# Issuing whole stretches of TensorE work between two value groups in four column groups

## The diff under test

A program goes through PE's order and collects the stretches that lie between two value groups and consist of steps of the listed kinds alone. Kinds that are not listed are the transposes and the float32r products of the convolutional attention (`conv_max`, `conv_exp`). In a collected stretch every product is issued as four products with 32 columns of the weights each, into the four 32-partition parts of the same PSUM tile. The order of the steps, their waits, operands and signals stay as they are. `tile(i)` only shortens slices.

```diff
+EITHER_SHAPE = {"score_tile", "max_tile", "conv_qk", "conv_v", "conv_pv", "global_qk", "local_qkv", "global_v", "fuse1", "fuse2", "ffn1", "ffn2", "logits", "ranks"}
+
+
+def by_columns(order):
+
+    chosen, run, behind = set(), [], None
+    for b, step in order:
+        if step[0] in EITHER_SHAPE:
+            run.append((b, step))
+            continue
+        columns = step[0] == "pv_group"
+        if columns and behind:
+            chosen.update(run)
+        run, behind = [], columns
+    return chosen
...
         orders, head_turns = all_steps()
+        in_columns = by_columns(orders["pe"])
...
+            def product(step, ps, n, weights, moving, start=True, stop=True):
+
+                if step not in in_columns:
+                    return mm(ps[:, n], weights, moving, start=start, stop=stop)
+                for c in range(0, P, CG):
+                    last = mm(ps[c:c + CG, n], weights[:, c:c + CG], moving, start=start, stop=stop)
+                return last
+
+            def tile(i):
+                return slice(i * P, (i + 1) * P)
...
             def conv_pv(b, i):
...
                 for j in range(NT):
-                    last = mm(ps[:, 0:C + 1], conv_prob(b, i // HT)[:, j, (i % HT) * P:(i % HT + 1) * P], cv_tok[:, j, :],
-                              start=(j == 0), stop=(j == NT - 1))
+                    last = product((b, ("conv_pv", i)), ps, slice(0, C + 1), conv_prob(b, i // HT)[:, j, tile(i % HT)],
+                                   cv_tok[:, j, :], start=(j == 0), stop=(j == NT - 1))
                 last.then_inc(full, 1)
...
-                mm(score_ps[n % 2][:, :], key_slot(b, quad)[0:KM, h, j * P:(j + 1) * P],
-                   q_stack[quad][0:KM, h, half * HN:(half + 1) * HN], start=True, stop=True).then_inc(score_full, 1)
+                product((b, ("score_tile", quad, n)), score_ps[n % 2], slice(0, HN), key_slot(b, quad)[0:KM, h, j * P:(j + 1) * P],
+                        q_stack[quad][0:KM, h, half * HN:(half + 1) * HN]).then_inc(score_full, 1)
...
             def second(b, use, h, w, count):
...
                     for k in range(2):
-                        last = mm(tail_ps[:, i * C:(i + 1) * C], hid[:, k, t * P:(t + 1) * P], w[:, k, :],
-                                  start=(k == 0), stop=(k == 1))
+                        last = product((b, use), tail_ps, tile(i), hid[:, k, tile(t)], w[:, k, :],
+                                       start=(k == 0), stop=(k == 1))
                 last.then_inc(tail_full, 1)
```

More of the change, by code:

```diff
@@ L1511, in x_tokens @@
                 for i in range(HT):
-                    last = turn(ps[:, i * C:(i + 1) * C], x_cm[:, (HT * h + i) * P:(HT * h + i + 1) * P])
+                    last = turn(ps[:, tile(i)], x_cm[:, (HT * h + i) * P:(HT * h + i + 1) * P])
                 last.then_inc(full, 1)
@@ L1517, in conv_qk @@
                 after(pe, x_in, (b + 1) * 16)
-                mm(ps[:, :], cqkT[:, :], x_cm[:, h * HN:(h + 1) * HN], start=True, stop=True).then_inc(full, 1)
+                product((b, ("conv_qk", h)), ps, slice(0, HN), cqkT[:, :], x_cm[:, h * HN:(h + 1) * HN]).then_inc(full, 1)
             def conv_v(b, h):
@@ L1522, in conv_v @@
                 for i in range(HT):
-                    last = mm(ps[:, i * C:(i + 1) * C], x_cm[:, (HT * h + i) * P:(HT * h + i + 1) * P], cvw[:, :],
-                              start=True, stop=True)
+                    last = product((b, ("conv_v", h)), ps, tile(i), x_cm[:, (HT * h + i) * P:(HT * h + i + 1) * P], cvw[:, :])
                 last.then_inc(full, 1)
@@ L1566, in a_channels @@
                 for i in range(HT):
-                    last = turn(ps[:, i * P:(i + 1) * P], a_tok[:, HT * h + i, :])
+                    last = turn(ps[:, tile(i)], a_tok[:, HT * h + i, :])
                 last.then_inc(full, 1)
@@ L1572, in global_qk @@
                 head_done(pe, b, ("a_channels", h))
-                mm(ps[:, :], gT[:, w, :], a_cm[:, h * HN:(h + 1) * HN], start=True, stop=True).then_inc(full, 1)
+                product((b, ("global_qk", w, h)), ps, slice(0, HN), gT[:, w, :], a_cm[:, h * HN:(h + 1) * HN])\
+                    .then_inc(full, 1)
             def local_qkv(b, i):
@@ L1577, in local_qkv @@
                 head_done(pe, b, ("a_channels", 1))
-                mm(ps[:, 0:3 * C], a_cm[:, i * P:(i + 1) * P], lT[:, :], start=True, stop=True).then_inc(full, 1)
+                product((b, ("local_qkv", i)), ps, slice(0, 3 * C), a_cm[:, tile(i)], lT[:, :]).then_inc(full, 1)
             def global_v(b, h):
@@ L1583, in global_v @@
                 for i in range(HT):
-                    last = mm(tail_ps[:, i * C:(i + 1) * C], a_cm[:, (HT * h + i) * P:(HT * h + i + 1) * P],
-                              gT[:, 2, :], start=True, stop=True)
+                    last = product((b, ("global_v", h)), tail_ps, tile(i), a_cm[:, tile(HT * h + i)], gT[:, 2, :])
                 last.then_inc(tail_full, 1)
@@ L1603, in max_tile @@
                 h, i, j = max_at(n)
-                mm(max_ps[max_bank(n)][:, :], q_stack[quad][0:KROWS, h, i * P:(i + 1) * P],
-                   key_slot(b, quad)[0:KROWS, h, j * HN:(j + 1) * HN], start=True, stop=True).then_inc(max_full, 1)
+                product((b, ("max_tile", quad, n)), max_ps[max_bank(n)], slice(0, HN), q_stack[quad][0:KROWS, h, i * P:(i + 1) * P],
+                        key_slot(b, quad)[0:KROWS, h, j * HN:(j + 1) * HN]).then_inc(max_full, 1)
             def guard(b, quad):
@@ L1642, in o_tokens @@
                 for i in range(HT):
-                    last = turn(tail_ps[:, i * P:(i + 1) * P], o_raw[:, quad, h, i * P:(i + 1) * P])
+                    last = turn(tail_ps[:, tile(i)], o_raw[:, quad, h, tile(i)])
                 last.then_inc(tail_full, 1)
@@ L1655, in o_channels @@
                     src = og_tok[:, t, :, :, :].rearrange("p q h d -> p (q h d)") if w == 0 else ol_tok[:, t, :]
-                    last = turn(tail_ps[:, i * P:(i + 1) * P], src)
+                    last = turn(tail_ps[:, tile(i)], src)
                 last.then_inc(tail_full, 1)
@@ L1661, in fuse1 @@
                 for k, w in enumerate((fgT, flT)):
-                    last = mm(tail_ps[:, :], w[:, m * C:(m + 1) * C], y_cm[:, k, h * HN:(h + 1) * HN],
-                              start=(k == 0), stop=(k == 1))
+                    last = product((b, ("fuse1", m, h)), tail_ps, slice(0, HN), w[:, m * C:(m + 1) * C],
+                                   y_cm[:, k, h * HN:(h + 1) * HN], start=(k == 0), stop=(k == 1))
                 last.then_inc(tail_full, 1)
@@ L1685, in x1_channels @@
                 for i in range(HT):
-                    last = turn(tail_ps[:, i * P:(i + 1) * P], x1[:, HT * h + i, :])
+                    last = turn(tail_ps[:, tile(i)], x1[:, HT * h + i, :])
                 last.then_inc(tail_full, 1)
@@ L1690, in ffn1 @@
                 tail_fill_at(b, ("ffn1", m, h))
-                mm(tail_ps[:, :], n1T[:, m * C:(m + 1) * C], y_cm[:, 0, h * HN:(h + 1) * HN],
-                   start=True, stop=True).then_inc(tail_full, 1)
+                product((b, ("ffn1", m, h)), tail_ps, slice(0, HN), n1T[:, m * C:(m + 1) * C],
+                        y_cm[:, 0, h * HN:(h + 1) * HN]).then_inc(tail_full, 1)
             def n2_channels(b, h):
@@ L1697, in n2_channels @@
                 for i in range(HT):
-                    last = turn(tail_ps[:, i * P:(i + 1) * P], rows[:, HT * h + i, 0:C])
+                    last = turn(tail_ps[:, tile(i)], rows[:, HT * h + i, 0:C])
                 last.then_inc(tail_full, 1)
@@ L1703, in logits @@
                 for i in range(NT):
-                    last = mm(tail_ps[:, i * E:(i + 1) * E], y_cm[:, 1, i * P:(i + 1) * P], gate[:, :],
-                              start=True, stop=True)
+                    last = product((b, ("logits",)), tail_ps, slice(i * E, (i + 1) * E), y_cm[:, 1, tile(i)], gate[:, :])
                 last.then_inc(tail_full, 1)
@@ L1712, in ranks @@
                 oh = onehot[:, :, :].rearrange("p t e -> p (t e)")
-                mm(tail_ps[:, 0:NT * E], tri[:, :], oh, start=True, stop=True)
-                mm(tail_ps[:, NT * E:2 * NT * E], ones[:, :], oh, start=True, stop=True).then_inc(tail_full, 1)
+                product((b, ("ranks",)), tail_ps, slice(0, NT * E), tri[:, :], oh)
+                product((b, ("ranks",)), tail_ps, slice(NT * E, 2 * NT * E), ones[:, :], oh).then_inc(tail_full, 1)
             def end_fill(h, *use):
```

## The computation

```python
def conv(x, wq, bq, wk, bk, wv, bv):                  # (8, 128, 32, 32), N = 1024 tokens
    q, k, v = project(x)                              # 16, 16 and 128 channels
    attn = softmax(einsum('bnd,bdm->bnm', q, k))
    return x + einsum('bcj,bij->bci', v, attn)

def global_mha(x, in_w, in_b, out_w, out_b, nh=8):    # hd = 16
    q, k, v = split(x @ in_w.T + in_b)
    attn = softmax(einsum('bqhd,bkhd->bhqk', q, k) / sqrt(hd))
    return einsum('bhqk,bkhd->bqhd', attn, v) @ out_w.T + out_b

t = tokens(conv(x))
a = layer_norm(t)
comb = concat(global_mha(a), local_mha(a))            # local: 4 heads, window of 5
u = layer_norm(a + silu(comb @ fus_w1.T) @ fus_w2.T)
v = layer_norm(u + silu(u @ ffn_w1.T) @ ffn_w2.T)
t = t + v
t = t + experts(layer_norm(t))                        # 8 experts, top 1, capacity 1280
```

## Baseline

| what | value |
|---|---|
| time, median of 3 runs | 1699.57 us (1688.93 to 1705.12) |
| the profiled execution: its time, its span | 1695.85 us, 1694.1 us |
| PE busy | 1547.7 us (91%), 8475 products |
| PE weight loads busy | 785.7 us (46%), 8475 loads |
| DVE busy | 1310.9 us (77%) |
| ACT busy | 1005.3 us (59%) |
| POOL busy | 723.0 us (43%) |
| chain that ended last | PE 63%, DVE 17%, ACT 7%, DMA 5%, issue 3%, POOL 3% |

### Its profile

How to read it: one execution, slowest core, us unless ns; L and a number is a source line. 1 busy time by engine, 2 the same in 40 slices (tenths; PEclk the granted TensorE clock), 3 DMA queues, 4 the chain that set the end, 5 groups by cost and what they waited for, 6 DMA issues and landing times.

```text
span 1694.1 us, 24958 instructions
## 1 busy us (share of the span) xinstructions
PE 1547.7 (91%) x8475; PEld 785.7 (46%) x8475; DVE 1310.9 (77%) x2791; ACT 1005.3 (59%) x1907; POOL 723.0 (43%) x1126
## 2 busy tenths in 40 slices
PE   7778999999999999999999999999989988879993
PEld 4524334544454344434543454435533432449992
DVE  5487898789788988897877878897868762638984
ACT  2302756667766776677656667676666576315543
POOL 4203311126542564346433544644565356224562
PEclk8867999999999999999999999999999998979996
DMA  2355640152225222422144212421163111033335
GB/s 74 111 135 172 231 130 10 36 178 72 79 83 150 64 82 82 136 77 82 48 130 117 82 58 99 118 94 54 60 166 100 67 38 47 7 89 110 106 119 215
DMA packets 122899, 165.38 MB, mean 98 GB/s; under 512 B 14134, under 2 KB 86891, under 8 KB 122772
## 3 DMA queue, kind: packets, MB, share of 16 engines
q1 hardware_dynamic: 115284, 153.60, 29.9%
q0 software_dynamic: 4608, 7.30, 1.3%
q10 hardware_dynamic: 2880, 2.88, 0.5%
HBM read 104.41 MB, written 61.15 MB: 98 GB/s over the span
## 4 chain that ended last, share of the span: by engine, by line
PE 63%; DVE 17%; ACT 7%; DMA 5%; issue 3%; POOL 3%; SPq 1%; POOLq 0%; ACTq 0%; DVEq 0%
PE bank L1635 11%; PE bank L1604 9%; PE bank L1623 9%; PE bank L1557 7%; DVE gmax L2274 6%; PE bank L1869 4%; PE bank L1474 4%; DVE cmax L2207 3%; PE bank L1549 2%; PE bank L1672 2%; ACT prob L1997 2%; PE bank L1662 2%; DMA kv_d<-lqkv 2%; PE bank L1578 1%; DMA gparts_d<-parts 1%
## 5 line engine op out<-in xcount | busy, mean ns | idle before, releaser
L1997 ACT ACTIVATE prob<-bank 128x512 f32<-128x512 f32 x1024 | 572.3, 596 | 283.0 <-PE bank L1623 281.0
L2274 DVE TENSOR_REDUCE gmax<-bank 128x1 f32<-128x512 f32 x1024 | 656.3, 681 | 61.5 <-PE bank L1604 59.0
L1604 PE MATMUL bank<-k_stack,q_stack 96*128 96x512 bf16 x1024 | 398.1, 395 | 32.8 <-DVE gmax L2274 15.7
L1623 PE MATMUL bank<-q_stack,k_stack 99*128 99x512 bf16 x1024 | 391.7, 389 | 24.9 <-ACT prob L1997 18.0
L1635 PE MATMUL bank<-prob,v_tok 128*32 128x512 f32 x2048 | 277.8, 616 | 0.0
L1604 PEld LDWEIGHTS bank<-k_stack,q_stack 96*128 96x128 bf16 x1024 | 100.7, 99 | 258.6 <-DVE gmax L2274 142.2
L1381 POOL TENSOR_TENSOR lprod<-ls,kv_win 128x640 f32<-128x640 f32 x64 | 81.0, 1287 | 270.2 <-DVE ls L2333 270.2
L1623 PEld LDWEIGHTS bank<-q_stack,k_stack 99*128 99x128 bf16 x1024 | 99.8, 99 | 190.7 <-ACT prob L1997 121.1
L1374 POOL TENSOR_TENSOR lprod<-ql_tok,kv_win 128x640 f32<-128x640 f32 x64 | 99.6, 1577 | 136.7 <-DMA ql_tok<-ql_d 135.9
L1557 PEld LDWEIGHTS bank<-cv_tok,cprob 128*128 128x128 f32 x960 | 114.4, 192 | 21.9 <-DVE t_tok L2241 11.3
L1557 PE MATMUL bank<-cv_tok,cprob 128*128 128x129 f32 x960 | 121.1, 279 | 1.3 <-DVE t_tok L2241 0.4
(11 more groups left out here) (294 smaller groups left out, 2558.2 us busy)
## 6 DMA issues: line engine op xcount, KB each, us to landing
kv_win<-kv_d SPq DMA_DIRECT2D x32, 1280.0 KB, 5.7
kv_d<-lqkv SPq DMA_DIRECT2D x64, 128.0 KB, 3.0
gparts_d<-cprob SPq DMA_DIRECT2D x24, 256.0 KB
gparts_d<-parts SPq DMA_DIRECT2D x24, 256.0 KB
q_stack<-gparts_d SPq DMA_DIRECT2D x32, 192.0 KB, 3.2
k_stack<-gparts_d SPq DMA_DIRECT2D x16, 384.0 KB, 5.5
rows_d<-rows SPq DMA_DIRECT2D x10, 528.0 KB, 5.8
cprob<-rows_d SPq DMA_DIRECT2D x8, 660.0 KB, 5.5
```

Source lines behind the costliest of these rows:

```text
L1604: mm(max_ps[max_bank(n)][:, :], q_stack[quad][0:KROWS, h, i * P:(i + 1) * P], key_slot(b, quad)[0:KROWS, h, j * HN:(j + 1) * HN], start=Tr ...
L1623: mm(score_ps[n % 2][:, :], key_slot(b, quad)[0:KM, h, j * P:(j + 1) * P], q_stack[quad][0:KM, h, half * HN:(half + 1) * HN], start=True, ...
L1997: nc.scalar.activation(prob[:, g % 2, h, :], score_ps[n % 2][:, :], ACT.Exp).then_inc(exp_made, 1)
L2274: v.tensor_reduce(gmax[:, h, i, j:j + 1], max_ps[max_bank(n)][:, :], AX.X, ALU.max)\
```

## Expected

PE was taken to set the pace where the change acts. Removed switches save 25 us of its time, about two thirds of it on the chain, so 16 us off the kernel gave 1683 us, between 1662 and 1714.

## On the chip

The changed kernel took 1681.55 us (median of nine runs, 1671.99 to 1686.32), the kernel before 1693.81 us beside it (nine runs, among them the three of the table above).

A forecast was written before the change was run, and what follows sets the result against it.

The forecast's parts named there:

- The switch costs 0.24 us for each group: At a value group's two ends, changing PE between full width and column groups costs some 0.24 us per group.
- About 105 stretches of 256: Some 105 of 256 stretches hold neither transpose nor float32r product, which saves 25 us of PE's time.
- Issue should keep up: A group's eight weight loads take 0.16 us in all, so issue keeps up with 0.22 us per score product.
- The strongest counter case: Chosen stretches: column tiles take 0.27 us, not 0.22; 47 us against 25 saved, near 1722 us (over 1% slower: 0.22).
- About two thirds of it lie on the chain, 16 us: Of the 25 us saved on PE, about two thirds lie on the chain, 16 us off the kernel's time.
- The rest goes into waits for DVE, which is 85% busy: The remainder of PE's saved 25 us becomes waiting for DVE, which is 85% busy from 500 to 700 us.

## Review

### Why the prediction was right, and where a step was off

The prediction gave 1683 us with a range from 1662 to 1714, against a measured 1681.55 us. It gave 0.41 to "faster by over 1%" and 0.37 to "within 1%"; the measured 0.8% is the second of these. That the two times agree to 1.5 us is luck in part: 16 us were taken off 1699.57 us, the median of three runs of the kernel before, nine runs of it gave 1693.81 us, and the gain was 12.9 us. A start that was 5.8 us too high and a gain that was 3 us too large mostly cancel.

The main cause of the outcome: PE no longer changes between full width and four column groups at the two ends of 101 of the 255 stretches between value groups, which takes some 24 us off PE's busy time (1547.7 to 1523.4 us, both at a mean granted clock of 0.952). About half of it reaches the end (12.9 us over all runs, of which some 3 us may be a higher clock; 9.6 us between the two profiled executions), and the rest turns into waits of PE.

- "The switch costs 0.24 us for each group": right. The traces give 0.09 us on the way into a value group and 0.14 us on the way out, 0.23 us together, and nothing with both neighbours in column form. With a full-width step put back at both ends of each stretch, so that a stretch has four switches instead of none, the kernel took 1703.56 us, 0.5% more than before, though three quarters of the added column products were still there. That shows that the switches, and not the column form, carry the gain.
- "About 105 stretches of 256": near, but by luck. The prediction counted 12 of 33 in one batch, which would be 93 of 256, and does not say how it came to 105; the kernel has 101. Of the 24.3 us that PE's busy time fell, 101 x 0.23 = 23 us are switches by this price. Two routing steps (`logits`) gave some 2.4 us more by the column form itself: each took 0.75 us instead of 1.9 us.
- "Issue should keep up": right for PE's products. A score tile as four products and four loads takes 0.219 us, at full width 0.220 us. The strongest counter case, 0.27 us for a tile, did not come about; the short float32 products kept their pace as well (the eight products of a `fuse2` step, 16 records before and 64 now, take 1.75 us from the step's start to the next in the changed kernel and 1.78 us in the kernel before).
- "About two thirds of it lie on the chain, 16 us": the term that was too high; it was 12.9 of 24.3 us, 53%. The reading under it, a chain almost wholly over PE from 500 to 700 us, was generous: PE has 80% of the chain there, and 66% from the first value group to the last. In the 101 changed stretches themselves the time fell by 16.5 us (474.3 to 457.8 us), as much as was forecast for the whole kernel; the 154 unchanged stretches then became 5.2 us longer (804.1 to 809.3 us), and the forecast had no term for that.
- "The rest goes into waits for DVE, which is 85% busy": the place is right in the main, the reason wrong. Of PE's waits between the first value group and the last, those that end on DVE grew from 21 to 30 us, those on ACT from 24 to 28 us. But with ACT's exponentials and DVE's maxima cut to half their columns in both kernels, and DVE busy for 65%, the change was worth 9.7 us, not more; PE's idle time rose by 14 us, as it had by 13 us without the cut, and the waits on DVE still grew, from 17 to 27 us. A busy share of a neighbour was read as a limit.
- What stands in its place: PE's order is fixed, and a PE that gets ahead meets its next input at nearly the old time, in stretches that were not changed too. With the first and last score tile of the same 101 stretches cut to half, at full width, some 19 us of PE's work went away without any new column product, and 9.0 us came through (about 12 at an equal granted clock, an estimate). So the order costs a good part of the gain whatever makes PE faster. That it costs the same share in both cases is not shown: PE's idle time rose by 3.7 us there, against 12.7 us with the change, and a few us of waiting may belong to the column form. Which chains end these waits is only read from the traces: the waits grow a little at many steps (for the exponentials from 18.0 to 22.0 us, for the routing from 2.1 to 4.1 us), and around 700 us the chain that ended last runs over DVE and POOL through the windowed attention where it had run over PE. That latency of these chains, step by step, is the cause was not tried apart.

One run stays partly open: with only the middle step of each stretch at full width, two switches came back in 95 stretches, worth 0.21 us a pair by the traces, and the kernel still was 7.5 us faster than before (1683.74 us). At equal granted clock some 15 of the expected 20 us are found in PE's busy time in these stretches; a higher clock and 4.4 us less waiting kept most of them out of the time, and some 5 us are not accounted for.

### What to carry to other kernels

Before a gain on the busiest engine is booked, look at its start-to-start distances for the price of what is removed, and then at its idle time between the same two marks before and after: here 24 us of work went away, 13 us of waiting came instead, in a fixed order where PE was 95% busy. Look at the stretches that were not changed as well: they gave back 5 of the 16.5 us that the changed ones had saved. Compare busy times only at the same granted clock: 0.958 against 0.952 hid some 10 us of PE's work in one of these runs. When some products must use column groups, put their neighbours into the same form as a whole: a single full-width score tile between them cost 0.2 us here, a float32 step 0.3 us, and splitting wide products into four cost nothing. A neighbour that is 85% busy is no proof that it takes the rest; relieving it is the test.

### What the runs showed of the hardware

Products with a very short moving side gained from the form itself. The gate's logits are eight products of 8 columns; by the lines view, split by shape, from 300 to 1300 us of the changed kernel, four such steps ran at full width (16 records each) and two in columns (64 records each):

```profile
L1498 PE MATMUL bank<-gate,y_cm 128*128 128x8 f32 x64 | 7.7, 256 | 0.0
...
L1500 PE MATMUL bank<-gate,y_cm 128*32 128x8 f32 x128 | 1.5, 178 | 0.0
```

That is 7.7 / 4 = 1.9 us against 1.5 / 2 = 0.75 us for a step, with four times the instructions. The weight loads show the same ratio. At full width a float32 load takes 192 ns, and 64 of them are done in 7.5 us, one in 0.12 us; a load of 32 columns takes 109 ns, and 128 of them, four groups side by side, are done in 1.5 us, one in 0.012 us:

```profile
L1498 PEld LDWEIGHTS bank<-gate,y_cm 128*128 128x128 f32 x64 | 7.5, 192 | 1.4 <-ACT y_cm L1926 1.2
...
L1500 PEld LDWEIGHTS bank<-gate,y_cm 128*32 128x32 f32 x128 | 1.5, 109 | 0.7 <-ACT y_cm L1926 0.6
```

At full width the loads are under way for 7.5 of the 7.7 us of the products, so they probably set the pace of the step; that was not tried apart.

In bfloat16 a load of 128 columns takes 99 ns and one of 32 columns 96 to 97 ns, so one load gains nothing there, but four side by side are done in 0.12 us. The Trainium skill, "TensorEngine Tiling (Array Packing)", Restrictions and Gotchas, lists fast weight load as excluded by column tiling. No run here shows whether fast weight load is at work at full width; with 0.22 us for a score tile in either form the loads stayed hidden.

Out of a full-width float32 product the switch cost more than out of a bfloat16 one: the `local_qkv` step alone at full width between column steps took 0.84 us for 0.65 us of columns, 0.19 us more, with 0.10 us on the way in, where a score tile in its place had 0.10 us on the way out.
